# One ring of paired state rows made into two rings of single rows in a decoder layer with a state-space scan

### What does this kernel compute?

```
x_dbl = jnp.einsum('ke,bel->bkl', x_proj_w, u)
dt_lo = x_dbl[:, :DR]
Bm = x_dbl[:, DR:DR + DS]
Cm = x_dbl[:, DR + DS:]
delta = jax.nn.softplus(jnp.einsum('er,brl->bel', dt_proj_w, dt_lo) + dt_proj_b[None, :, None])
A = -jnp.exp(A_log)

def step(state, xs):
    d_t, B_t, C_t, u_t = xs
    dA = jnp.exp(d_t[..., None] * A)
    state = state * dA + (d_t * u_t)[..., None] * B_t[:, None, :]
    y_t = jnp.einsum('ben,bn->be', state, C_t)
    return (state, y_t)
...
_, ys = jax.lax.scan(step, state0, xs)
y = jnp.moveaxis(ys, 0, -1)
y = y + D[None, :, None] * u
y = y * jax.nn.silu(z)
...
x = x + _L0_attn_ref(_layernorm(x, axis=-1), L0_attn_Wq, L0_attn_Wk, L0_attn_Wv, L0_attn_Wo)
x = x + _L0_xattn_ref(ctx_1024, _layernorm(x, axis=-1), L0_xattn_in_proj_w, ...)
x = x + _L0_ffn_ref(_layernorm(x, axis=-1), L0_ffn_gate_w, L0_ffn_w1, L0_ffn_w2, L0_ffn_shared_w1, L0_ffn_shared_w2)
```

### What was edited?

The ring of pairs becomes two rings of the same total size. B row n is fetched when B product n-4 is done, C row n when C product n-4 is done, each by a transfer of its own. In SyncE's step n stand the load of B row n+1 and then that of C row n-1, and the C product waits for its own row.

```diff
-        bcn = sb("bcn", [P, BR, 2, S])
+        bn = sb("bn", [P, BR, S])
+        cn = sb("cn", [P, BR, S])
...
-                def load_states(n):
-                    b, g, s = n // (NG * STEPS), n // STEPS % NG, n % STEPS
-                    if g == 0 and s == 0:
+                def load_b(n):
+                    b, s = n // (NG * STEPS), n % STEPS
+                    if n % (NG * STEPS) == 0:
                         sp.wait_ge(s_bcst, 16 * b + 16)
                     if n >= BR:
+                        sp.wait_ge(s_dBu, n - BR + 1)
+                    sp.dma_start(bn[:, n % BR, :], bc_d[b, s:s + 1, :].to_broadcast([P, S])).then_inc(s_bn[n % BR], 16)
+
+                def load_c(n):
+                    b, s = n // (NG * STEPS), n % STEPS
+                    if n >= BR:
                         sp.wait_ge(s_hC, n - BR + 1)
-                        sp.wait_ge(s_dBu, n - BR + 1)
-                    src = bc_d[b, :, :].rearrange("(r n) s -> n r s", r=2)[s:s + 1, :, :]
-                    sp.dma_start(bcn[:, n % BR, :, :], src.to_broadcast([P, 2, S])).then_inc(s_bc[n % BR], 16)
+                    sp.dma_start(cn[:, n % BR, :], bc_d[b, DS + s:DS + s + 1, :].to_broadcast([P, S])).then_inc(s_cn[n % BR], 16)
...
-                    if 0 <= n < LAST:
-                        load_states(n)
+                    if 0 <= n + 1 < LAST:
+                        load_b(n + 1)
+                    if 0 <= n - 1 < LAST:
+                        load_c(n - 1)
...
-                    pool.wait_ge(s_bc[n % BR], 16 * (n // BR) + 16)
+                    pool.wait_ge(s_bn[n % BR], 16 * (n // BR) + 16)
                     if n >= RD:
                         pool.wait_ge(s_scan, n - RD + 1)
-                    pool.tensor_tensor(dBu[:, n % RD, :], du[:, e, :], bcn[:, n % BR, 0, :], ALU.mult).then_inc(s_dBu, 1)
+                    pool.tensor_tensor(dBu[:, n % RD, :], du[:, e, :], bn[:, n % BR, :], ALU.mult).then_inc(s_dBu, 1)
 
                 def c_product(n):
                     pool.wait_ge(s_scan, n + 1)
+                    pool.wait_ge(s_cn[n % BR], 16 * (n // BR) + 16)
                     if n >= RH:
                         pool.wait_ge(s_sum, n - RH + 1)
-                    pool.tensor_tensor(hC[:, n % RH, :], hst[:, n % RD, :], bcn[:, n % BR, 1, :], ALU.mult).then_inc(s_hC, 1)
+                    pool.tensor_tensor(hC[:, n % RH, :], hst[:, n % RD, :], cn[:, n % BR, :], ALU.mult).then_inc(s_hC, 1)
```

More of the change, by code:

```diff
@@ L221, in mixer_phase @@
         s_bcst = sem("s_bcst")
-        s_bc = [sem(f"s_bc{i}") for i in range(BR)]
+        s_bn = [sem(f"s_bn{i}") for i in range(BR)]
+        s_cn = [sem(f"s_cn{i}") for i in range(BR)]
         s_x2st = sem("s_x2st")
```

### Where does the old version spend its time?

How to read it: one execution, slowest core, us unless ns; L and a number is a source line. 1 busy time by engine, 2 the same in 40 slices (tenths; PEclk the granted TensorE clock), 3 DMA queues, 4 the chain that set the end, 5 groups by cost and what they waited for, 6 DMA issues and landing times. The chain is left out here.

```text
span 2294.3 us, 37407 instructions
## 1 busy us (share of the span) xinstructions
PE 2132.3 (93%) x12520; PEld 1593.4 (69%) x12521; DVE 1138.2 (50%) x1905; ACT 920.5 (40%) x2053; POOL 1256.6 (55%) x1177
## 2 busy tenths in 40 slices
PE   4799999999999999999984699999999999999998
PEld 1365555565555655556542589999999999999997
DVE  3255645666467675576543334344443444444442
ACT  1344454554545445445531323233333433343332
POOL 0176666665678766787773465444444444444443
PEclk8999799987999899998876799999999999999999
DMA  3255546364454654545531435455455555445543
GB/s 114 80 164 165 144 126 175 114 180 132 127 173 111 185 142 133 149 109 160 154 97 45 162 61 125 83 112 115 111 115 116 132 132 114 111 113 148 118 83 57
DMA packets 124700, 286.08 MB, mean 125 GB/s; under 512 B 14032, under 2 KB 14160, under 8 KB 121056
## 3 DMA queue, kind: packets, MB, share of 16 engines
q1 hardware_dynamic: 89024, 208.02, 30.5%
q0 software_dynamic: 35568, 76.70, 17.7%
HBM read 238.18 MB, written 47.84 MB: 125 GB/s over the span
## 5 line engine op out<-in xcount | busy, mean ns | idle before, releaser
L361 POOL TENSOR_TENSOR dBu<-du,bcn 128x512 f32<-128x512 f32 x256 | 326.7, 1276 | 228.0 <-DMA bcn<-bc_scratch 201.7
L367 POOL TENSOR_TENSOR hC<-hst,bcn 128x512 f32<-128x512 f32 x256 | 332.6, 1300 | 88.0 <-DVE hst L607 81.6
L607 DVE TENSOR_TENSOR_SCAN hst<-bank,dBu 128x512 f32<-128x512 f32 x256 | 310.9, 1215 | 108.4 <-POOL dBu L361 72.1
L1420 PE MATMUL bank<-xh,w1h 128*128 128x256 f32 (+1 forms) x1728 | 275.6, 281 | 6.1 <-issue 6.1
L1420 PE MATMUL bank<-xl,w1h 128*128 128x256 f32 (+1 forms) x1728 | 276.0, 282 | 0.0
L1420 PE MATMUL bank<-xh,w1l 128*128 128x256 f32 (+1 forms) x1728 | 275.2, 281 | 0.0
L1368 DVE TENSOR_TENSOR a<-bank,silu 128x256 f32<-128x256 f32 (+1 forms) x216 | 91.3, 423 | 361.6 <-ACT silu L1293 361.6
L1235 POOL DMA_INDIRECT out<-y,gone x142 | 228.4, 1609 | 55.3 <-issue 41.2
L1420 PEld LDWEIGHTS bank<-xh,w1h 128*128 128x128 f32 (+1 forms) x1728 | 234.3, 180 | 14.8 <-issue 10.2
L436 ACT ACTIVATE prob<-bank,nmx 128x128 f32<-128x128 f32 (+3 forms) x256 | 133.2, 520 | 276.4 <-DVE nmx L600 265.8
L912 PE MATMUL bank<-qk 32*128 32x128 f32 (+3 forms) x512 | 223.3, 518 | 13.0 <-ACT prob L436 12.9
(11 more groups left out here) (166 smaller groups left out, 3450.6 us busy)
## 6 DMA issues: line engine op xcount, KB each, us to landing
bcn<-bc_scratch SPq DMA_DIRECT2D x256, 512.0 KB, 4.9
raw<-in_w SPq DMA_DIRECT2D x18, 1408.0 KB
wqkv<-in_wqkv SPq DMA_DIRECT2D x16, 768.0 KB, 7.6
raw<-in_w SPq DMA_DIRECT2D x18, 512.0 KB
xa<-in_x SPq DMA_DIRECT2D x4, 1024.0 KB, 8.5
xb<-in_x SPq DMA_DIRECT2D x4, 1024.0 KB, 8.7
out<-xb SPq DMA_DIRECT2D x4, 1024.0 KB, 7.2
xn_scratch<-ln SPq DMA_DIRECT2D x4, 1024.0 KB, 8.9
```

Source lines behind the costliest of these rows:

```text
L361: pool.tensor_tensor(dBu[:, n % RD, :], du[:, e, :], bcn[:, n % BR, 0, :], ALU.mult).then_inc(s_dBu, 1)
L367: pool.tensor_tensor(hC[:, n % RH, :], hst[:, n % RD, :], bcn[:, n % BR, 1, :], ALU.mult).then_inc(s_hC, 1)
L607: v.tensor_tensor_scan(hst[:, n % RD, :], DA[n % 2][:, :], dBu[:, n % RD, :], 0.0, ALU.mult, ALU.add).then_inc(s_scan, 1)
L1420: ins = pe.matmul(dst, wp[par][:, k, off + o:off + o + m], xp[:, k, :], start=(i == 0), stop=(i == 3 * NK - 1))
```

### How long did it take before?

| | before |
|---|---|
| time, median of 3 runs | 2296.15 us (2293.01 to 2296.62) |
| profiled execution, time and span | 2296.11 us, 2294.3 us |
| TensorE busy (matmul) | 2132.3 us, 93% |
| VectorE / ScalarE / GpSimd busy | 50% / 40% / 55% |
| mean granted TensorE clock | 0.938 |
| B product (L361): busy, idle just before it | 326.7 us, 228.0 us |
| C product (L367): busy, idle just before it | 332.6 us, 88.0 us |
| first and last load of rows start at | 83.6 us, 1181.9 us |

### Did it help?

New time over old: 0.9915, so faster.

| | before | after |
|---|---|---|
| time, median of 4 runs | 2296.39 us (2293.01 to 2299.32) | 2278.47 us (2271.07 to 2278.89) |
| ratio | | 0.9915, interval 0.9891 to 0.9939 |
| span of the profiled execution | 2294.3 us | 2269.3 us |
| mean granted TensorE clock | 0.938 | 0.951 |
| B product: idle just before it | 228.0 us | 6.7 us |

The change makes the kernel faster by 0.85%, which is 19.5 us of 2296.4 (14 to 25 by the interval; the two medians lie 17.9 us apart). The profiled execution is the fastest of the changed kernel's four, so its trace shows 25 us, somewhat more than the median does.

A forecast was written before the change was run, and what follows sets the result against it. The prediction took TensorE to set the pace, with at most 42 us of gaps to close. It summed 24 us of gaps and 8 us for the clock to 32 us, so about 2264 us, range 2238 to 2290 us.

The forecast's parts named there:

- nearly all of the 201.7 us of waiting would go: GpSimd's wait for rows, over 143 of 256 steps: each row gets some 12 us to land, so most vanishes.
- little of it lay on the path: TensorE, 100 to 1188 us: at most 42 us of gaps can be closed out of GpSimd's 201.7 us wait.
- the loop through the load: GpSimd's step: two products cover 2.5 us of a 4.9 us landing, leaving about 2.4 us of waiting.
- TensorE sets the pace: From 100 to 1188 us: TensorE is busy 1,046 of 1,088 us, so at most 42 us of gaps close.
- the term of 24 us of gaps to be closed: TensorE's weight loads: all 14 us waiting for the C product and half of the 20 us for the softmax.
- The term for the clock: TensorE's granted clock, whole phase: fewer gaps should lift it, worth 8 us.
- the forecast's sum of 32 us: Whole kernel: 24 us of TensorE's gaps plus 8 us for the clock, giving about 2264 us.
- The slower end: Row loads: more late landings, or a C row held behind a B row, give about 2305 us; slower, chance 0.07.

### Why was the prediction right in its direction and too large in its sum?

The main cause is the one that was forecast: the B row was requested one step ahead of its use, and its landing of 4.9 us did not fit beside the two products of 1.27 us of that step. With the request moved forward, GpSimd's wait for rows fell from 201.7 us to nothing, and the kernel took 0.9915 of its time. The kernel before with nothing but a fifth slot for its pairs, the same transfers asked for one step earlier, took 0.9922 of it, and the changed kernel with the B row alone asked for late again took 0.9974.

- That nearly all of the 201.7 us of waiting would go, and that little of it lay on the path, was right: 201.7 us of waiting were worth 19.5 us of time. Only 24.4 us of it stood in the last 23 of the 256 steps, and these alone became 19.9 us shorter.
- The forecast let the loop through the load leave 2.4 us of waiting in each step. The loop closes over two steps, and in five of the last 23 steps of the kernel before the wait was 1.25 us a step. This figure was no term of the sum.
- The step that failed is "TensorE sets the pace", taken for the whole phase from one sum of 1,046 busy us in 1,088, and with it the term of 24 us of gaps to be closed. TensorE's idle time in the phase was 41.7 us before and 41.6 us after. Gaps behind the C product and the softmax did shrink (14.0 to 6.2 and 19.9 to 16.5 us), and with both traces cut at the same work, 9.2 us of idle time went in steps 29 to 34 and in the last 23 steps. But 9.7 us came up in the 200 steps between, where TensorE's waits for VectorE grew from 15.0 to 23.9 us. In those 200 steps, where fills are dealt out, TensorE was busy 839 of 864 us, and they went from 864.15 to 868.28 us. In the last 23 steps TensorE did not set the pace: GpSimd started a B product every 3.76 us and waited for rows alone, and with the request moved forward five such steps took 2.45 us each. The slack looked like work because TensorE ran at half clock for much of it: 71.37 us busy of 80.45 in the last 23 steps at a clock of 0.75, against 57.29 of 60.51 at 0.92 after.
- The term for the clock, 8 us, was mis-sized: in the profiled executions the time lost at half clock fell from 94.4 to 62.3 us, by 32 us. Of the two terms, one was nothing and the other four times as large. The 32 us are not all time won, as slow work that fills a wait costs nothing: the phase became 26.1 us shorter. That the forecast's sum of 32 us came near the trace's 25 us is in part chance.
- The forecast of 2264 us is 14 us under the median of 2278.5 us, which the range holds. A sum by stretches gives less: steps 29 to 34 and the last 23 steps gained 30 us in the traces, and the 200 steps between gave 4 us back.
- The slower end, twice as many transfers landing later, did not come about: a row landed in 3.3 us where the pair took 4.9 us, and no C product waited for its row. The shorter landing is not the main cause either: the fifth slot gave the same gain with pairs that land in 4.9 us, and single rows with the B row asked for late kept 0.26% (0.04 to 0.48).

What holds the 200 steps between back by 4 us is not settled. In the two traces with four pairs they took 863 and 864 us, in the other four 867 to 872 us. VectorE, beside products that now run back to back, was busy for 28 us longer there (551.94 to 580.20 us). Half of that is one copy (13.42 to 27.05 us), and with that copy moved to ScalarE the kernel took 0.9926 of the time before, no better than without the move. The other half was not tested.

### What carries over to other kernels?

Count how many steps ahead a ring really asks: a slot that two consumers release is asked for when the later of them is done, so four slots were here one step of lead and not three, and one more slot was worth as much as the split. A high busy share of TensorE over a phase proves no bound: cut the phase at the same work and read the granted clock beside the busy time, since slack that another engine forces can stand there as slow work. Only the stretches that the wait paces pay back when it goes, here 23 of 256 steps for the most part.

### What did the runs show of the hardware?

- Half the bytes took two thirds of the time: 512 KB landed in 4.9 us and 256 KB in 3.3 us (medians, same queue). If a landing is a fixed part and one that grows with the bytes, these two give 1.7 us fixed (twice 3.3 less 4.9), an estimate. The Trainium skill, in "DMA: Bandwidth & Descriptors", section "Anatomy of one DMA — SWDGE (gpsimd) path", puts a fixed part of about 2.0 us on transfers issued by GpSimd; the estimate for these, issued by SyncE, is near it.
- A copy of 128x512 on VectorE that took 0.43 us in some places took 6.13 us with GpSimd's products back to back: it began 0.32 us after the start of one product and ended 0.3 us after the end of the fourth product behind that one (783.54 and 1.25 make 784.79, against 785.08). The Trainium skill says, in "SBUF — State Buffer", section "SBUF: two separate sides", that GpSimd's operations share one pair of ports with those of VectorE that run in a two-port mode, as an fp32 copy within SBUF does, or read two inputs from SBUF, and that whichever starts first has the pair for its whole instruction while the other is blocked. The trace agrees that the copy was held, and shows the wait last over four more products that began after it; that the ports are what held it, no run here shows.
- TensorE ran at half clock for 41 us with no gap in its busy time (41.00 of 41.00 us at 0.50, the changed kernel with the B row asked for late). It had stood idle for 2.96 us ahead of a softmax just before. Full busy time in those 41 us did not by itself bring the clock back; from 1141 to 1145 us it was granted 1.00.
